# A decoder layer's opening: projections in pair order, ten part buffers, values last, and another order of the closing adds

## The edit

The items come in the order in which pairs need them: of a batch, first the query and key columns of pairs 0 and 1 for both chunks, then those of pairs 2 and 3. Items rotate through four PSUM banks, the gate uses the other four. Ten part buffers lie in the memory of the probabilities (three before, elsewhere). The stacks of pair 0 are issued behind the store of item 6, on the same queue. Maxima of pair 0 start after item 12; the value projections come last, with 26 of the 38 maxima between them. Six maxima of pair 1 run ahead of pair 0's steps. Three weights load later, behind x. At the end the shared part is added and chunk 2 normalised ahead of the last chunk's expert adds, and the last store is halved.

```diff
+PARTS_RING = 10
-SMALL = 16 * 13
+SMALL = 16 * 10
+        self.head_units = 6
-        return range(self.nu * at // (4 * sum(cost)), ...)
+        head = self.head_units if first else 0
+        rest = self.nu - head
+        return range(head + rest * at // (4 * sum(cost)), head + rest * (at + cost[e]) // (4 * sum(cost)))
-        parts = carve(region_m, "m", [ITEMS, 3, CH], BF16)
+        parts = region_r[:, probs_at:probs_at + PARTS_RING * 3 * CH // 2].bitcast(BF16).rearrange("p (r s t) -> p r s t", r=PARTS_RING, s=3)
-        EARLY_UNITS = [range(3 * e, 3 * e + 3) for e in range(6)]
-        EARLY_BANKS = (6, 7)
+        ORDER = [(n, m) for n0 in range(0, NCH, CPB) for m0 in range(2) for n in range(n0, n0 + CPB) for m in (m0, m0 + 2)]
+        KEYS_AFTER, VALUES_AFTER, UNITS_AFTER, STACKS_AFTER = 9, 11, 12, 6
+        SLOTS = N_ITEMS - UNITS_AFTER + 2 * NCH
+        EARLY_UNITS = [range(SELF.nu * e // SLOTS, SELF.nu * (e + 1) // SLOTS) for e in range(SLOTS)]
+        LONE_UNITS = EARLY_UNITS[N_ITEMS - UNITS_AFTER].start
+        def early_banks(k):
+            return (6, 7) if k < LONE_UNITS else (0, 1, 2)
@@ SyncE
-            for n in range(NCH):
-                for m in range(4):
-                    store_parts(4 * n + m, n, m, (q_parts_d, k_parts_d)[m // KD], m % KD)
-                if n == CPB - 1:
-                    wait_stored(4 * CPB)
+            for it, (n, m) in enumerate(ORDER):
+                store_parts(it, n, m, (q_parts_d, k_parts_d)[m // KD], m % KD)
+                if it == STACKS_AFTER:
+                    sync.wait_ge(parts_stored[0], 16 * 4)
                     sync.wait_ge(set_up, 5)
                     load_stacks(ss, 0, 0)
             load_stacks(ss, 1, 1)
...
+            stores = [(TPC * n, TPC * (n + 1)) for n in range(NCH - 1)] + [(NT - TPC, NT - 2), (NT - 2, NT)]
@@ ScalarE
-                act.activation(gate[:, k // 2, ...], PS[:, k, :], ACT.Copy).then_inc(gate_out, 1)
+                act.activation(gate[:, k // 2, ...], PS[:, 4 + k, :], ACT.Copy).then_inc(gate_out, 1)
-                if it >= ITEMS:
-                    act.wait_ge(parts_stored[it % ITEMS], 16 * (it // ITEMS))
+                if it >= PARTS_RING:
+                    act.wait_ge(parts_stored[(it - PARTS_RING) // 4], 16 * 4)
...
             act.dma_start(rows[:], x.rearrange("b (t p) d -> p (b t) d", p=P)).then_inc(rows_in, 16)
+            for dst, src in ((wo_s, w_out), (wq_s, w_q), (wxo_s, w_o)):
+                act.dma_start(dst, src.rearrange("(k p) n -> p k n", p=P)).then_inc(weights_in, 16)
+            for group in parts_stored:
+                act.wait_ge(group, 16 * 4)
@@ TensorE, first pair, ahead of the wait for the top rows
+                    if first:
+                        for k in range(A.head_units):
+                            max_unit(A, s, 1, 1, k, A.unit_banks)
                     pe.wait_ge(s.top_rows_in, 48 * (n + 1))
@@ TensorE, opening
+            for it, (n, m) in enumerate(ORDER):
+                pe.wait_ge(xT_in[n], 16)
+                if it >= 4:
+                    pe.wait_ge(whole_ready, it - 3)
+                for k in range(KD):
+                    mm = pe.matmul(PS[:, it % 4, :], wqkv_s[:, k, m * P:(m + 1) * P], feat_a[:, k, n * CH:(n + 1) * CH],
+                                   start=(k == 0), stop=(k == KD - 1))
+                mm.then_inc(projected, 1)
+                if it == KEYS_AFTER:
+                    project_keys()
+                if it == VALUES_AFTER:
+                    project_values()
+                if it == UNITS_AFTER:
+                    first_units(range(0))
+                if it >= UNITS_AFTER:
+                    first_units(EARLY_UNITS[it - UNITS_AFTER])
+            pe.wait_ge(whole_ready, N_ITEMS)
+            for n in range(NCH):
+                for v in range(2):
+                    first_units(EARLY_UNITS[N_ITEMS - UNITS_AFTER + 2 * n + v])
+                    if n:
+                        pe.wait_ge(v_taken, 2 * n + v - 1)
                     for u in range(2):
                         t0 = n * CH + (2 * v + u) * P
                         for k in range(KD):
                             mm = pe.matmul(PS[:, 4 + v, u * D:(u + 1) * D], feat_a[:, k, t0:t0 + P], wqkv_s[:, k, 2 * D:3 * D], ...)
                     mm.then_inc(v_ready, 1)
@@ VectorE, opening: the same order as TensorE
+            for it, (n, m) in enumerate(ORDER):
+                take_whole(it, m, n % CPB)
+                if it:
+                    take_rest(it - 1)
...
+                if it >= UNITS_AFTER:
+                    first_units(EARLY_UNITS[it - UNITS_AFTER])
+            for units in EARLY_UNITS[N_ITEMS - UNITS_AFTER:]:
+                first_units(units)
@@ VectorE, end
-            add_experts(n, 0, first_added)
-            v.wait_ge(first_added, TPC * NCH)
-            add_experts(n, 1, second_added)
-            normalise(n3, n - 1)
-            v.wait_ge(second_added, TPC)
             v.wait_ge(down_done, FH // P * NCH)
             for u in range(TPC):
                 row = rows[:, TPC * n + u, :]
-                v.tensor_tensor(row, PS[...], row, ALU.add).then_inc(n3.added, 1)
+                v.tensor_tensor(row, PS[...], row, ALU.add).then_inc(down_added, 1)
+            normalise(n3, n - 1)
+            v.wait_ge(down_added, TPC)
+            add_experts(n, 0, first_added)
+            v.wait_ge(first_added, TPC * NCH)
+            add_experts(n, 1, n3.added)
             moments(n3, n)
             normalise(n3, n)
```

More of the change, by code:

```diff
@@ L126, in units_of @@
         at = sum(cost[:e]) * 4 + cost[e] * quarter
-        return range(self.nu * at // (4 * sum(cost)), self.nu * (at + cost[e]) // (4 * sum(cost)))
+        head = self.head_units if first else 0
+        rest = self.nu - head
+        return range(head + rest * at // (4 * sum(cost)), head + rest * (at + cost[e]) // (4 * sum(cost)))
     def unit_bank(self, k):
@@ L290, in decoder_layer @@
         iota_t = sb("iota_t", [1, 48])
-        gate_in, wqkv_in, small_in, ident_in, cross_w_in, rows_in = map(sem, (
-            "gate_in", "wqkv_in", "small_in", "ident_in", "cross_w_in", "rows_in"))
+        gate_in, wqkv_in, small_in, ident_in, weights_in, rows_in = map(sem, (
+            "gate_in", "wqkv_in", "small_in", "ident_in", "weights_in", "rows_in"))
         xT_in, oxT_in = sems("xT_in", NCH), sems("oxT_in", NCH)
@@ L304, in decoder_layer @@
             "projected", "whole_ready", "part1_ready", "rest_ready", "part2_ready", "part3_ready"))
-        parts_stored = sems("parts_stored", ITEMS)
+        parts_stored = sems("parts_stored", NCH)
         set_up = sem("set_up")
@@ L382, in decoder_layer @@
         slot_stored = sems("slot_stored", 2)
-        final_step, first_added, second_added, out_stored = map(sem, ("final_step", "first_added", "second_added", "out_stored"))
+        final_step, first_added, down_added, out_stored = map(sem, ("final_step", "first_added", "down_added", "out_stored"))
         block = ctx.enter_context(nc.Block())
@@ L420, in store_parts @@
                 dst = dst_d[:, g0:g0 + 2, :, c * CH:(c + 1) * CH].rearrange("s g r t -> (g r) s t")
[L421 to L425, removed]
+                sync.dma_start(dst, parts[:, it % PARTS_RING, :, :]).then_inc(parts_stored[it // 4], 16)
             def load_stacks(s, n, p):
@@ L500, in _ @@
             load_stacks(ss, 1, 1)
-            wait_stored(N_ITEMS)
+            for group in parts_stored:
+                sync.wait_ge(group, 16 * 4)
             self_attention(SELF, ss)
@@ L553, in _ @@
             out_v = out.rearrange("b (t p) d -> p (b t) d", p=P)
[L554 to L557, removed]
+            stores = [(TPC * n, TPC * (n + 1)) for n in range(NCH - 1)] + [(NT - TPC, NT - 2), (NT - 2, NT)]
+            for t0, t1 in stores:
+                sync.wait_ge(n3.normed, t1)
+                sync.dma_start(out_v[:, t0:t1, :], rows[:, t0:t1, :]).then_inc(out_stored, 16)
+            sync.wait_ge(out_stored, 16 * len(stores))
             for r in range(2):
@@ L576, in part3 @@
                 pool.wait_ge(part2_ready, it + 1)
-                pool.tensor_tensor(parts[:, r, 2, :], rest[:, r, :], parts[:, r, 1, :], ALU.subtract).then_inc(part3_ready, 1)
+                pool.tensor_tensor(parts[:, it % PARTS_RING, 2, :], rest[:, r, :], parts[:, it % PARTS_RING, 1, :], ALU.subtract).then_inc(part3_ready, 1)
             for it in range(N_ITEMS):
@@ L693, in _ @@
                      (bo_b, b_o.rearrange("(o t) -> o t", o=1).to_broadcast([P, D])),
-                     (ebias_b[:], expert_bias.rearrange("(o t) -> o t", o=1).to_broadcast([P, NE])),
-                     (wo_s, w_out.rearrange("(k p) n -> p k n", p=P)), (wq_s, w_q.rearrange("(k p) n -> p k n", p=P)),
-                     (wxo_s, w_o.rearrange("(k p) n -> p k n", p=P))]
+                     (ebias_b[:], expert_bias.rearrange("(o t) -> o t", o=1).to_broadcast([P, NE]))]
             for dst, src in small:
@@ L701, in _ @@
```

(66 more changed lines are left out.)

## What the kernel has to compute

```python
x   = layernorm(x + self_attention(x))          # x: 2 x 1024 x 256, f32; 16 heads of 16
x   = layernorm(x + cross_attention(x, ctx))    # ctx: 2 x 77 x 256
x   = layernorm(x + shared_ffn(x) + routed(x))  # 16 experts, the best 2 of each token

def self_attention(x):
    q, k, v = split(x @ w_qkv)
    q = q * sigmoid(gate)[head, t % cycle[head]]
    s = q @ k.T / 4, causal
    return softmax(s) @ v @ w_out
```

## Where the time went without the edit

| | before |
|---|---|
| median of 3 runs | 832.54 us (829.99 to 832.82) |
| profiled execution | 831.32 us, span 829.6 us |
| TensorE busy | 747.8 us (90%) |
| VectorE busy | 459.2 us (55%) |
| ScalarE busy | 309.9 us (37%) |
| GpSimd busy | 181.6 us (22%) |
| TensorE busy, granted clock, 40 to 60 us | 13.54 us, 0.85 |
| the same, 80 to 100 us | 12.35 us, 0.62 |
| the same, 100 to 120 us | 17.66 us, 0.87 |

### One profiled run, no edit

One profiled execution on the slowest core, in us unless ns is written; L12 is line 12 of the kernel. 1 busy time (PEld: TensorE's weight loads), 2 busy tenths in 40 slices (PEclk: granted clock), 3 DMA queues, 4 the chain that ended last, 5 costly groups with the idle time before them and its releaser, 6 DMA issues.

```text
span 829.6 us, 12797 instructions
## 1 busy us (share of the span) xinstructions
PE 747.8 (90%) x3876; PEld 389.1 (47%) x3877; DVE 459.2 (55%) x963; ACT 309.9 (37%) x478; POOL 181.6 (22%) x204
## 2 busy tenths in 40 slices
PE   5967699999899999899898999999999999999991
PEld 2633133433333333265532456655565666666551
DVE  3637698998788993345565544055113333333276
ACT  2432146656556657632166523311112222222130
POOL 5424021222121121142011100005741000000572
PEclk9989599999999999999999899999999999999996
DMA  9563825246246202114001169301212222222243
GB/s 267 188 154 104 176 52 122 49 90 122 54 82 122 52 7 53 45 48 152 4 18 39 28 182 349 102 0 64 102 51 63 89 89 84 87 88 70 77 141 99
DMA packets 79440, 78.03 MB, mean 94 GB/s; under 512 B 33486, under 2 KB 71195, under 8 KB 77851
## 3 DMA queue, kind: packets, MB, share of 16 engines
q1 hardware_dynamic: 69676, 60.75, 27.9%
q10 hardware_dynamic: 6648, 8.34, 3.4%
q0 software_dynamic: 3072, 8.39, 3.1%
HBM read 47.05 MB, written 25.03 MB: 87 GB/s over the span
## 4 chain that ended last, share of the span: by engine, by line
PE 66%; DVE 13%; issue 8%; POOL 4%; DMA 4%; ACT 3%; SPq 1%; DVEq 0%; POOLq 0%; ACTq 0%
PE PS L1235 10%; PE PS L1307 10%; DVE tops L1439 7%; PE PS L983 6%; PE PS L1244 5%; PE PS L1326 5%; PE PS L924 5%; PE PS L970 5%; POOL region_r L678 4%; PE PS L1099 3%; PE PS L942 3%; PE PS L1113 2%; PE PS L1068 2%; PE PS L1129 1%; PE PS L928 1%
## 5 line engine op out<-in xcount | busy, mean ns | idle before, releaser
L1439 DVE TENSOR_REDUCE tops<-PS 128x1 f32<-128x512 f32 (+3 forms) x304 | 180.9, 651 | 27.9 <-PE PS L928 13.7
L745 ACT ACTIVATE region_r<-PS 128x1024 f32<-128x1024 f32 (+2 forms) x192 | 145.1, 809 | 104.4 <-PE PS L970 104.0
L924 PE MATMUL PS<-region_r 96*128 96x128 bf16 (+3 forms) x576 | 111.3, 284 | 14.1 <-DVE tops L1439 13.0
L1235 PE MATMUL PS<-feat_b,region_s 128*128 128x512 f32 x256 | 116.2, 600 | 1.7 <-DVE region_r L1591 1.1
L970 PE MATMUL PS<-region_r 128*128 128x512 bf16 (+3 forms) x384 | 89.5, 330 | 8.2 <-DMA region_r<-region_r 4.4
L924 PEld LDWEIGHTS PS<-region_r 96*128 96x128 bf16 x576 | 44.6, 100 | 99.1 <-DVE tops L1439 78.4
L983 PE MATMUL PS<-region_r 128*32 128x512 f32 (+3 forms) x768 | 83.6, 510 | 6.4 <-DVE region_s L1515 6.4
L1307 PE MATMUL PS<-region_r,region_m 128*128 x188 | 88.7, 594 | 0.5 <-ACT region_m L864 0.4
L613 POOL TENSOR_SCALAR_AFFINE_SELECT region_r<-region_r 128x512 f32<-128x512 f32 x64 | 40.6, 634 | 181.4 <-ACT region_r L745 181.4
L1235 PEld LDWEIGHTS PS<-feat_b,region_s 128*128 128x128 f32 x256 | 48.8, 192 | 52.8 <-issue 50.7
L1809 DVE TENSOR_TENSOR region_m<-region_m,PS 128x256 f32<-128x256 f32 x47 | 19.8, 422 | 88.0 <-ACT region_m L870 88.0
(11 more groups left out here) (143 smaller groups left out, 884.1 us busy)
## 6 DMA issues: line engine op xcount, KB each, us to landing
region_r<-in_rw_dram SPq DMA_DIRECT2D x12, 1024.0 KB, 12.0
slots_x_d<-ntop SPq DMA_DIRECT2D x8, 768.0 KB, 4.5
region_m<-slots_x_d SPq DMA_DIRECT2D x47, 128.0 KB, 2.0
slots_y_d<-region_m SPq DMA_DIRECT2D x47, 128.0 KB, 1.7
q_parts_d<-region_m SPq DMA_DIRECT2D x8, 384.0 KB, 2.6
k_parts_d<-region_m SPq DMA_DIRECT2D x8, 384.0 KB, 2.6
region_r<-q_parts_d SPq DMA_DIRECT2D x8, 384.0 KB, 4.9
region_r<-k_parts_d SPq DMA_DIRECT2D x8, 384.0 KB, 7.4
```

The source lines that it names most:

```text
L745: act.activation(probs[:, st % A.slots, 2 * hp:2 * hp + 2, q0:CH], PS[:, 2 + 2 * hp:4 + 2 * hp, q0:CH], ACT.Exp, scale=SCALE).then_inc(s.e ...
L924: mm = pe.matmul(bank[:, a * w:(a + 1) * w], q_st[0:STACK, p, h0 + a, i * P:(i + 1) * P], k_st[0:STACK, p, h0 + a, k0:k0 + w], start=(a == ...
L1235: mm = pe.matmul(PS[:, 2 * (h % 2) + w, :], ws[:, k, h * P:(h + 1) * P], feat_b[:, k, n * CH:(n + 1) * CH], start=(k == 0), stop=(k == KD ...
L1439: v.tensor_reduce(tops[:, h0:h0 + nh, i, kc], PS[:, banks[k % len(banks)], 0:nh * w].rearrange("p (a w) -> p a w", a=nh), AX.X, ALU.max).t ...
```

## Forecast, written ahead of the run

Everything behind pair 0's first scores was taken to run in one chain. First scores 12 us sooner, 3 us from maxima run ahead and 2.4 us at the end sum to 17 us: 832.5 becomes 816 us, range 808 to 824.

## On the chip

Run time went down by 1.6%.

| | before | after |
|---|---|---|
| median of 3 runs | 832.54 us (829.99 to 832.82) | 818.76 us (816.93 to 818.92) |
| ratio, 95% interval | | 0.9837 (0.98 to 0.9873) |
| profiled execution, span | 831.32 us, 829.6 us | 818.76 us, 817.0 us |
| TensorE busy | 747.8 us (90%) | 745.1 us (91%) |
| VectorE busy | 459.2 us | 460.3 us |

The account below looks back on a forecast made before the run.

Parts of the forecast that it names:

- The first step: Opening: the stacks of pair 0 are asked for behind item 6 at about 28 us, 14 us sooner than 42.10 us.
- The second step: From the request for pair 0's stacks to first scores: 14, 15, 27 and 5 us, 61 us where there were 59.
- The last leg: Just before pair 0's first scores: 5 us for the top rows.
- The strongest way to the other side: Opening: x, moved weights and stores hold pair 0 back by all 17 us, ending at 834 us; within 0.5% 0.05, slower 0.02.
- the forecast's premise: Whole kernel: everything behind pair 0 runs in one chain, so a microsecond won before first scores is one at the end.
- The six maxima run ahead: Pair 0: six of pair 1's maxima move into the wait for the top rows, 3 us counted of 3.9 us.
- The end: Behind the last gather: one normalisation (1.05 us) and four shared adds (1.33 us) leave the chain, 2.4 us.

## Afterwards

### Why the prediction was right, and where its terms were off

The kernel went from 832.54 to 818.76 us, 13.8 us less; 816 us was forecast, within 808 to 824.

**The main cause** is that the first pair's real scores start 8.80 us sooner (92.45 instead of 101.25 us), and ten part buffers make that possible. With three buffers put back and all else left as changed, they started at 100.92 us, so 8.47 of the 8.80 us were gone, and the kernel took 824.13 us: the cast of an item waited up to 9.00 us for a store to free its buffer. The stacks were still asked for 6.17 us sooner than before there; what came behind lost that again. Two other parts of the new opening are worth less. With the items in the old order first scores came 2.29 us later, and with the first batch's value pieces ahead of the stacks' request 4.06 us later. These three add up to more than 8.80 us, so they overlap; how was not traced, and some of it is TensorE's clock, which stood at its lower level for 18 to 20 us ahead of the first scores in each of the three, and for 9.0 us in the changed kernel. The gate's own banks, with which the projections start at 12.81 instead of about 15.1 us, were not tried by themselves.

**The first step, a request for the stacks at 28 us, 14 us sooner, was forecast too early.** It came at 31.57 us, 10.5 us sooner. TensorE began at 12.81 us and had seven items at 24.9 us, about as forecast, but from there to the store of the seventh item it took 6.2 us and not 4: each item's second cast waits for VectorE, which takes the next item first, one of VectorE's subtractions took 1.65 us instead of 0.68, and GpSimd's last two took about 1.5 us each.

**The second step, 61 us from the request to first scores, came out at 60.9 us, by errors that cancel: that was luck.** Stacks landed after 12.3 us (14 forecast). Twelve maxima took 18.4 us (15), though only three of the four items counted there were left, the first having run before the stacks landed; one of the three ran at TensorE's lower clock and took 3.10 us instead of 1.73. The eight value pieces with 26 maxima took 20.5 us (27): from piece to piece it was mostly 2.3 to 2.6 us, because TensorE's maxima of 512 columns cost 0.2 to 0.3 us each between the pieces of 1.73 us. The last leg, from the last piece to the scores, took 9.7 us (5).

**The mis-sized term that mattered is that last leg.** The top rows travelled for 6.07 us instead of 1.82 us. The strongest way to the other side had named the reason, the load of x and three weights issued just then, at a price of the whole gain; it cost 4.25 us. With these 3 MB moved behind the top rows, on SyncE's queue, first scores came at 87.86 us and the next pair's maxima were folded 5.03 us sooner; that kernel took 809.89 us. So the cause is shown; pair 2's stacks, the other load close to the rows, were still issued right behind them. Held back on ScalarE's queue instead, the rows travelled 1.85 us, but ScalarE needed 8.58 us to issue the weights and began its exponentials 5.85 us later, and the kernel took 823.92 us: first scores 3.93 us sooner became a fold of the next pair's maxima 6.02 us later. So the forecast's premise, that a microsecond won before the first scores is one at the end, failed there, since the edit that won it held up ScalarE behind them.

**The six maxima run ahead, 3 us forecast of 3.9,** gave 3.16 us: pair 0 took 23.53 us to the fold instead of 26.69 us, and 26.68 us with those maxima put back.

**The end, 2.4 us forecast,** gave 3.54 us: 2.84 us from the shared adds and the normalisation leaving the chain behind the last gather (put back, 6.13 us from the adds to the statistics as before, 3.29 us in the changed kernel), and 0.70 us behind the statistics, with the last store halved, which the forecast had left out. With the adds and the normalisation put back and the store left halved that last stretch took 6.37 us, so the 0.70 us don't come from the order; the halved store was not tried by itself.

**What the sum leaves over.** 8.80 + 3.16 + 3.54 = 15.5 us, but the profiled span fell by 12.6 us. The stretch in between, hardly touched by the change, took 688.47 us before and 691.37 us after, and between 687.1 and 691.9 us in all eight kernels profiled. That scatter goes with the granted clock: in the four kernels with the shortest stretch (687.1 to 688.5 us) TensorE was at its lower level for 15.0 to 18.1 us of it, in the four with the longest (690.3 to 691.9 us) for 23.0 to 27.3 us. It was 18.1 us before and 24.1 us after; 6.0 us more at half the clock cost up to 3.0 us, an estimate from these two numbers, and 2.9 us are missing. Why the clock falls more often in one execution than in another stays open, and whether the change has a part in it too.

### What to carry to other kernels

When items go through a ring into DRAM and come back, count what a full ring does to everything queued behind a large load, and not only to the request itself: three buffers cost 4.4 us ahead of the request and 4.1 us more behind it. A tiny transfer that the chain waits for should have the DMA engines to itself: here 3 MB of loads that nobody needs for a long time tripled its time, and the place to put them is an engine that has nothing to compute. Read a gain of a few microseconds at the points of the trace next to the edit, not from the total, when the rest of the kernel scatters by as much, and look at how long the clock was low in that rest.

### What the hardware showed that was not expected

The top rows, three transfers of 8 KB, took 1.82 us behind their last issue before the change and 6.07 us with 3 MB on another engine's queue. The Trainium skill, page "DMA: Bandwidth & Descriptors", section "Issuing engines are not separate DMA queues", says that transfers started by different engines run on the same 16 DMA engines and interleave; the trace agrees. The same section calls the time that a sequencer spends on starting a transfer "usually small relative to the DMA itself". Here it was not small: behind a 2 MB load the next issue alone held ScalarE for 5.67 us and SyncE for 7.41 us, of 16.8 and 15.0 us from that issue to its landing, and all three weights held ScalarE for 8.58 us; in the changed kernel, behind the same load, they took 2.03, 0.65 and 0.67 us. What set these lengths was not tried.

TensorE's granted clock in stretches of 4 us of the changed kernel (stretch, length, busy time of PE, PEld, DVE, ACT and POOL, clock, DMA share, GB/s):

```profile
84.00:88.00 4.00, 2.67 (x23) 1.35 (x23) 3.67 (x9) 0.87 (x1) 0.20 (x1) 1.00 0.99 323
88.00:92.00 4.00, 0.00 (x0) 0.00 (x0) 0.96 (x2) 0.41 (x1) 0.00 (x0) 0.79 1.17 356
92.00:96.00 4.00, 3.54 (x12) 1.41 (x13) 1.54 (x4) 2.05 (x2) 0.10 (x1) 0.50 1.01 191
```

TensorE waited 4.60 us before the first scores, and they ran at 0.50, the lower of its two levels (1.2 of 2.4 GHz): two of them took 1.03 us. Where the rows came at once and ScalarE held its loads back, the same two took 0.60 us. That looks like a price of the wait, but with x and the weights on SyncE's queue nothing waited for the rows, and the two took 1.03 us as well: the clock had fallen at about 86.8 us, a microsecond before them. So that the wait makes the clock fall is not shown.
